# Down projections of three pairs of cms chunks by seven block products

## The chip, the cores and the metric

One core of a Trainium2 chip runs the whole program in one launch. The metric is the device time of that launch in microseconds (us). The engines are TensorE (PE, matmuls; PEld is its weight load), VectorE (DVE), ScalarE (ACT), GpSimd (POOL) and SyncE (SP), whose queue issues nearly all DMA transfers. Each engine works through its own list in order; between engines only semaphores set the order.

## The reference, cut to what matters

The input x is [4 batches, 512 tokens, 512 features] in float32. Two layers follow, each a conditioning block and a small adapter with a norm. The part that the change touches is the cms block of the conditioning block:

```python
attn_out = softmax_attention(x) @ Wp + bp                 # [512, 512] per batch
cms_out = gelu(attn_out @ cW1 + cb1) @ cW2 + cb2          # 512 -> 2048 -> 512
cms_out = cms_out + target_embed
concat = jnp.concatenate([attn_out, cms_out], axis=-1)
modifier = gelu(concat @ mW1 + mb1) @ mW2 + mb2           # 1024 -> 2048 -> 512
out = jnp.clip(x + cms_out + modifier, 0.0, 1.0)
```

After it comes the adapter (down to 256, gelu, up to 512, residual, layer norm).

## The kernel before, in words

**Rounds, chunks and slots.** The batches are taken two at a time, so two layers make four rounds. Activations lie transposed, features on the 128 partitions and the 512 tokens of a batch along a row; a tile is 128 x 512. The 2048 hidden features are cut into 8 chunks of 256 (2 tiles). A round is attention, then 16 slots, then the adapter. Slots 0 to 7 are the cms chunks, slots 8 to 15 the mod chunks. In slot n the up projection of chunk n runs beside the down projection of chunk n-1.

**Three matmuls for one.** Every factor is split into a high part in the reduced format fp32r and a low part, the rest. A product is hi x hi, hi x lo, lo x hi: three matmuls (lines 615 to 617, `tile`). The high part is a copy on ScalarE (`split_hi` L955 for weights, `hidden_hi` L1103 for hidden tiles), the low part a subtraction on VectorE (`split_lo` L1321, `hidden_lo` L1517). Weights go from `stage` (three buffers, filled by SP's DMAs) to `ring`, which TensorE reads.

**Seven block products.** An up projection is a product of a 2x2 block matrix of weights (feature half by hidden tile) with a 2x2 block matrix of operands (feature half by batch). It is done by seven block products Q1 to Q7 instead of eight (a Strassen-Winograd scheme). The sums of weight blocks that it needs (S1 to S4) are made by GpSimd in the stage buffer (`sums`, L550 to L555, 128 x 256 each); the operand sums T1 to T4 are made once. ScalarE copies Q1 and Q5 aside (`take`), VectorE combines (`combine`, L1504), ScalarE applies gelu (L1098) with the bias.

**Down projections.** In slots 9 to 15 the mod down projections are done by seven products too. Their hidden operand sums T1, T3, T2, T4 are made by GpSimd (`hidden_sum`, L562 to L574, 128 x 512). In the cms slots they are plain: `down` runs 8 tiles (batch by output tile) of 2 parts each, and VectorE adds each tile out of PSUM to `pc` (`down_add`, L1489 for the first chunk with the bias, L1493 after that).

**What sets the order.** Each engine's order in a slot is written out by hand: `mlp` for TensorE, `slot` for ScalarE and for VectorE, a loop for GpSimd, and the order of loads for SP. The up weights of the cms chunks (part "A", split in two groups of 4 and 3 blocks) are staged in buffers 0 and 1 in turn, the down weights (part "D") in buffer 2. A load waits until VectorE has split what the buffer held before.

Of the kernel before, what the change touches and what calls it, by code (L numbers as in the profile page):

```python
# [9 lines left out]
P = 128  # L10
D = 512
T = 512
KT = D // P
# [9 lines left out]
BLK = 256  # L23
# [7 lines left out]

BP, CB1, CB2, MB1, MB2 = 0, KT, KT + HID // P, 2 * KT + HID // P, 2 * KT + 2 * HID // P
# [7 lines left out]
LASTS = (CH - 1, SLOTS - 1)  # L40

# [17 lines left out]
UP_ORDER = ((Q1, Q5, Q6, Q2, Q7, Q4, Q3), (Q1, Q5, Q6, Q2, Q3, Q7, Q4))  # L59
# [5 lines left out]
FIRST_DRAIN = (Q1, Q5, Q6, Q4)  # L65

# [14 lines left out]

RING_A, RING_C, RING_DQ = ring_of("A"), ring_of("C"), ring_of("D")
# [15 lines left out]
HID_SUMS = (T1, T3, T2, T4)  # L98
CMS_T = {T1: 2, T2: 3, T3: 4, T4: 5}
# [14 lines left out]

def seven(n):

    return CH <= n < SLOTS - 1


def amid(n):  # L120

    return CH < n < SLOTS - 1
# [14 lines left out]
DOWN_BEFORE, ROUND_DOWNS = counts(lambda n: PRODUCTS if seven(n) else GROUP * KT)  # L137
HID_BEFORE, ROUND_HIDDEN = counts(lambda n: PRODUCTS if seven(n) else 4)
ROUND_HSUMS = len(HID_SUMS) * (SLOTS - 1 - CH)

SPLIT = ((0, 1, 2, 3), (0, 3, 1, 2))
# [6 lines left out]
def weight_stream():  # L148
# [18 lines left out]
    def down(r, n):  # L167
        pieces.append(((r, "D", n), 2))
        ops.append((r, "D", n))

# [9 lines left out]
    for r in range(ROUNDS):  # L180
# [4 lines left out]
        for n in range(CH):  # L185
            if n and n - 1 not in LASTS:
                down(r, n - 1)
            up(r, n + 1, 0)
            if n in LASTS:
                down(r, n)  # L190
            up(r, n + 1, 1)
# [26 lines left out]
for piece_key, stage_at in PIECES:  # L218

    stage_loads[stage_at] += 2 if piece_key[1] in ("A", "C") else 1  # L220
    STAGE_NTH[piece_key] = stage_loads[stage_at]
    STAGE_FREE[piece_key] = LAST_OP[stage_held[stage_at][-1]] if stage_held[stage_at] else N_FOLD
    stage_held[stage_at].append(piece_key)

SUMMED = []
for sum_r in range(ROUNDS):
    for sum_n in range(1, CH):
        SUMMED.append((sum_r, "A", sum_n))
    SUMMED += [(sum_r, "A", CH), (sum_r, "C", CH)]
# [8 lines left out]
def build(nc, x_t, codes, roles, fold_w, cms_w, mod_w, ada_w, vecs, avecs, out):  # L238
# [3 lines left out]
    with ctx:  # L242
# [18 lines left out]
        vc = place("vc", [P, XTILES, T], F32R)  # L261
        pc = place("pc", [P, GROUP, KT, T], F32, at=vc_at + HI_AT[T3] * tile_bytes)
# [6 lines left out]
        stage = [place(f"stage{n}", [P, STAGE_BLOCKS, BLK]) for n in range(3)]  # L269
        fold_staging = place("fold_staging", [P, 4, PIECE], F32, at=stage_at)  # L270
# [90 lines left out]
        def staged(key):  # L361

            first, n = PARTS[key[1]][key[3]] if len(key) == 4 else (0, 4)
            return stage[STAGE_OF[key[:3]]][:, first:first + n, :]

        def ring_part(key, h):

            if len(key) == 4:
                at, n = RING_GROUP[key[1], key[3]], PARTS[key[1]][key[3]][1]
            else:  # L370
                at, n = RING_D if key[1] == "D" else PLAIN_RING[key[1]], 4
# [8 lines left out]

        def added_at(r, n, b, m):

            return seven_down_at(r, n, LAST_DRAIN[b, m // 2 * 2]) if seven(n) else plain_down_at(r, n, b, m)
# [7 lines left out]
        def prod_at(r, n, q):  # L391
            return r * ROUND_PRODUCTS + PROD_BEFORE[n] + UP_ORDER[amid(n)].index(q) + 1

# [22 lines left out]
        def raw_free(r, n, tile):  # L416

            if seven(n - 1):
                return operand_at(r, n - 1, (T1, T4, T3, T2)[tile])
            return hidden_at(r, n - 1, tile)  # L420

        def hsum_at(r, n, blk):
            return r * ROUND_HSUMS + len(HID_SUMS) * (n - CH) + HID_SUMS.index(blk) + 1
# [11 lines left out]
        def _(sp):  # L435
# [33 lines left out]

            def load_ada(r, b, q):  # L470
# [18 lines left out]
            for r in range(ROUNDS):  # L489
                load((r, "P"), cms_w[2 * (r // 2) * CH, :, :])  # L490
                load_up(r, 1)
                load_down(r, 0)
# [7 lines left out]
                for n in range(1, SLOTS):  # L500
# [9 lines left out]
                    if n < CH:  # L510
                        load_down(r, n)
                load_ada(r, 0, 1)
# [10 lines left out]
        def _(pool):  # L523
# [18 lines left out]
            def sums(key):  # L542

                s, done, at = stage[STAGE_OF[key]], SUM_AT[key], DOWN_AT if key[1] == "D" else UP_AT
# [5 lines left out]
                pool.tensor_tensor(part(S1), part(S2), part(A22), ALU.add).then_inc(sums_ready, 1)  # L550
                pool.tensor_tensor(part(S3), part(S2), part(A11), ALU.add).then_inc(sums_ready, 1)
# [23 lines left out]

            def residual(r, batch):
# [10 lines left out]
            for r in range(ROUNDS):  # L587
                for n in range(1, CH + 1):
                    sums((r, "A", n))
# [19 lines left out]
        def _(pe):  # L609
# [172 lines left out]
            def up(r, n, q):  # L782
                if q == Q1:
                    pe.wait_ge(w_lo, W_AT[r, "A", n, 0])
# [41 lines left out]
            def down(r, n, b):  # L826
                if b == 0:
# [4 lines left out]
                for m in range(KT):  # L832
# [4 lines left out]
                    elif n:  # L837
                        pe.wait_ge(added, plain_down_at(r, n - 1, 1, m))
                    tile(bank[4 + m][:, :],
                         [(ring[:, 0, (RING_D * BLK + k * D + m * P):(RING_D * BLK + k * D + (m + 1) * P)],  # L840
                           ring[:, 1, (RING_D * BLK + k * D + m * P):(RING_D * BLK + k * D + (m + 1) * P)],
                           ph_hi[:, MC * b + k, :], ph_lo[:, MC * b + k, :]) for k in range(MC)],
                         down_done,
                         (lambda k: pe.wait_ge(h_lo, hidden_at(r, n, k))) if b == 0 and m == 0 else None)

# [9 lines left out]
            def mlp(r):  # L855
                for n in range(SLOTS):
                    if n == 0:
                        up_plain(r)
                    elif n == CH:
                        up_parted(r)  # L860
                    elif n < CH:
                        for q in (Q1, Q5, Q6, Q2, Q7):
                            up(r, n, q)
                        down(r, n - 1, 0)
                        if n in LASTS:
                            down(r, n - 1, 1)
# [944 lines left out]
```

## Time and profile before

| | us |
|---|---|
| median of 3 runs | 2169.54 (2168.88 to 2170.97) |
| profiled execution, own time | 2169.18 |
| its span, first to last instruction | 2167.5 |
| TensorE busy | 2107.3 (97%), 9256 matmuls |
| VectorE busy | 1548.4 (71%) |
| ScalarE busy | 1042.0 (48%) |
| GpSimd busy | 646.2 (30%) |
| granted TensorE clock, mean | 0.998 |

Busy time is an average over stages with different limits. The span is one profiled execution; the time of a run has some 1.7 us around it. Matmuls overlap, so the mean time of one in a group (about 0.39 us) is not what one costs; that is read from the distance between starts. A wait is idle time of an engine before an instruction, put down to what released it last.

### The profile page before, as it was taken

The numbers are of one execution on the slowest core, as the hardware profiler recorded it, in microseconds if no ns is written. First come the engines' busy times: TensorE is split into PE (matmuls) and PEld (weight loads), VectorE is DVE, ScalarE is ACT, GpSimd is POOL, SyncE is SP. The second block draws the span as 40 slices with busy tenths as digits, with TensorE's granted clock in tenths as the row PEclk, the third lists the DMA queues.
The fourth block names the chain that finished last, engine by engine and source line by source line (L and its number), as shares of the span: only waits on it lengthen the run. The fifth ranks groups of instructions, "written<-read, shape, count | busy, mean of one in ns | idle before, by whom it ended". The sixth has DMA issues, their size and how long they took to land.

```text
span 2167.5 us, 24870 instructions
## 1 busy us (share of the span) xinstructions
PE 2107.3 (97%) x9256; PEld 1724.2 (80%) x9256; DVE 1548.4 (71%) x1923; ACT 1042.0 (48%) x1527; POOL 646.2 (30%) x644
## 2 busy tenths in 40 slices
PE   8999998999999998999999999899999999999997
PEld 6888886888878886888877888688887888778884
DVE  4366678776867668876776766977686865887776
ACT  5264445544446444544554544444454644354444
POOL 1001147453001116655000111854400011475420
PEclk9999999999999999999999999999999999999999
DMA  8101111112302111112312111121130311112111
GB/s 302 40 10 59 59 49 49 54 45 74 111 20 88 59 59 29 59 59 59 117 39 88 39 59 54 44 59 59 41 125 20 107 40 59 49 49 59 59 59 39
DMA packets 124615, 138.02 MB, mean 64 GB/s; under 512 B 5824, under 2 KB 100032, under 8 KB 123600
## 3 DMA queue, kind: packets, MB, share of 16 engines
q1 hardware_dynamic: 122912, 130.05, 18.8%
q10 hardware_dynamic: 1232, 6.29, 0.7%
q8 instruction: 74, 1.21, 0.2%
q14 instruction: 45, 0.37, 0.1%
q0 software_dynamic: 352, 0.11, 0.1%
HBM read 123.84 MB, written 12.58 MB: 63 GB/s over the span
## 4 chain that ended last, share of the span: by engine, by line
PE 83%; DVE 11%; ACT 3%; issue 2%; DMA 2%; SPq 0%; ACTq 0%; DVEq 0%
PE bank L615 27%; PE bank L617 27%; PE bank L616 27%; DVE ring L1321 2%; DVE vc L1363 2%; DMA fold_staging<-fold_w 1%; DVE pc L1493 1%; ACT ring L955 1%; DVE lsum L1695 1%; DVE xa L1358 1%; ACT raw L1098 0%; PE bank L923 0%; DVE xs L1700 0%; DVE xs L1653 0%; DVE xs L1685 0%
## 5 line engine op out<-in xcount | busy, mean ns | idle before, releaser
L550 POOL TENSOR_TENSOR stage<-stage 128x256 f32<-128x256 f32 x120 | 112.6, 938 | 1120.4 <-DMA stage<-cms_w 903.5
L1321 DVE TENSOR_TENSOR ring<-stage,ring 128x1024 fp32r<-128x1024 f32 (+1 forms) x312 | 365.1, 1181 | 103.8 <-ACT ring L955 103.5
L615 PE MATMUL bank<-ph_hi,ring 128*128 128x512 f32 x1048 | 410.6, 392 | 5.3 <-issue 2.4
L617 PE MATMUL bank<-ph_hi,ring 128*128 128x512 f32 x1048 | 407.9, 389 | 0.0
L616 PE MATMUL bank<-ph_lo,ring 128*128 128x512 f32 x1048 | 407.9, 389 | 0.0
L615 PE MATMUL bank<-xa,ring 128*128 128x512 f32 x1016 | 396.2, 390 | 5.7 <-DVE ring L1321 2.8
L617 PE MATMUL bank<-xa,ring 128*128 128x512 f32 x1016 | 395.3, 389 | 0.0
L616 PE MATMUL bank<-xa,ring 128*128 128x512 f32 x1016 | 395.3, 389 | 0.0
L955 ACT ACTIVATE ring<-stage 128x1024 fp32r<-128x1024 f32 (+1 forms) x312 | 296.3, 970 | 111.3 <-PE bank L617 78.3
L615 PEld LDWEIGHTS bank<-ph_hi,ring 128*128 128x128 f32 x1048 | 196.7, 188 | 53.7 <-issue 7.2
L616 PEld LDWEIGHTS bank<-ph_lo,ring 128*128 128x128 f32 x1048 | 196.8, 188 | 40.8 <-issue 0.7
L617 PEld LDWEIGHTS bank<-ph_hi,ring 128*128 128x128 f32 x1048 | 196.7, 188 | 40.8
L615 PEld LDWEIGHTS bank<-xa,ring 128*128 128x128 f32 x1016 | 190.7, 188 | 48.4 <-DVE ring L1321 7.9
L1517 DVE TENSOR_TENSOR ph_lo<-raw,ph_hi 128x512 fp32r<-128x512 f32 x312 | 213.7, 707 | 17.4 <-ACT ph_hi L1103 17.3
L617 PEld LDWEIGHTS bank<-xa,ring 128*128 128x128 f32 x1016 | 190.7, 188 | 39.6
L616 PEld LDWEIGHTS bank<-xa,ring 128*128 128x128 f32 x1016 | 190.7, 188 | 39.6
L615 PE MATMUL bank<-vc,ring 128*128 128x512 f32 x512 | 201.0, 393 | 16.9 <-DVE vc L1363 10.7
L617 PE MATMUL bank<-vc,ring 128*128 128x512 f32 x512 | 199.4, 389 | 0.0
L616 PE MATMUL bank<-vc,ring 128*128 128x512 f32 x512 | 199.3, 389 | 0.0
L1493 DVE TENSOR_TENSOR pc<-bank,pc 128x512 f32<-128x512 f32 x224 | 152.2, 688 | 60.6 <-PE bank L617 60.3
L1103 ACT ACTIVATE ph_hi<-raw 128x512 fp32r<-128x512 f32 x144 | 88.0, 629 | 200.2 <-PE bank L617 198.5
L1504 DVE TENSOR_TENSOR raw<-bank,snap 128x512 f32<-128x512 f32 x112 | 77.1, 688 | 144.5 <-PE bank L617 140.3
(159 smaller groups left out, 3187.0 us busy)
## 6 DMA issues: line engine op xcount, KB each, us to landing
stage<-mod_w SPq DMA_DIRECT2D x128, 256.0 KB, 3.3
stage<-cms_w SPq DMA_DIRECT2D x36, 512.0 KB, 3.6
stage<-mod_w SPq DMA_DIRECT2D x32, 512.0 KB, 4.8
stage<-cms_w SPq DMA_DIRECT2D x56, 256.0 KB, 4.2
fold_staging<-fold_w SPq DMA_DIRECT2D x16, 512.0 KB, 5.4
stage<-folded SPq DMA_DIRECT2D x16, 512.0 KB, 4.6
stage<-ada_w SPq DMA_DIRECT2D x16, 512.0 KB, 3.5
folded<-pc ACTq DMA_DIRECT2D x4, 1024.0 KB, 7.2
```

Of the source, the lines that this page charges most:

```text
L550: pool.tensor_tensor(part(S1), part(S2), part(A22), ALU.add).then_inc(sums_ready, 1)
L615: pe.matmul(dst, lh, rh, start=start and n == 0, stop=False, skip_group_check=not start)
L616: pe.matmul(dst, lh, rl, start=False, stop=False, skip_group_check=not start)
L617: done = pe.matmul(dst, ll, rh, start=False, stop=n == last, skip_group_check=not start)
L955: act.activation(ring_part(key, 0), staged(key), ACT.Copy).then_inc(w_hi, 1)
L1103: act.activation(ph_hi[:, tile, :], raw[:, tile, :], ACT.Copy).then_inc(h_hi, 1)
L1321: dve.tensor_tensor(ring_part(key, 1), staged(key), f32(ring_part(key, 0)), ALU.subtract).then_inc(w_lo, 1)
L1358: dve.tensor_tensor(xa[:, 8 + 4 * b + k:8 + 4 * b + k + 2, :], src[:, b, k:k + 2, :], f32(xa[:, 4 * b + k:4 * b + k + 2, :]), ALU.subtract ...
L1363: dve.tensor_tensor(block_lo(t, blk, j, n), src, f32(block_hi(t, blk, j, n)), ALU.subtract).then_inc(lo_sem, 1)
L1493: done = dve.tensor_tensor(acc, src, acc, ALU.add)
L1504: dve.tensor_tensor(raw[:, to, :], bank[BANK[q]][:, :], snap[:, 0, :], ALU.add).then_inc(combined, 1)
L1517: done = dve.tensor_tensor(ph_lo[:, at, :], src, f32(ph_hi[:, at, :]), ALU.subtract)
```

## The change

The first six cms chunks are taken as three pairs (0,1), (2,3), (4,5). The down projection of a pair is one block product: output half by chunk for the weights, chunk by batch for the hidden tiles, each block now two tiles deep, done by seven products of 12 matmuls. Products Q1, Q5 (and from the pair before, Q4 and Q2) run in the slot of the odd chunk, Q3, Q6, Q7 in the slot of the even chunk after it; so an odd slot has four and an even slot three (slot 1 has two). Chunks 6 and 7 keep the plain form, both now in slot 7. The rest of the diff serves this:

- The pair's weights are a new part "E": four DMAs of 256 KB into a buffer that spans stage 1 and 2, four sums of 128 x 512 by GpSimd, four splits (1024, 512, 1024, 1024 elements). The up weights "A" of the cms chunks all go through stage 0.
- GpSimd makes the hidden sums T1, T3, T2, T4 for two tiles each (8 per pair); 14 hidden operand tiles are split per pair instead of 8. The raw hidden tiles of odd chunks (`raw_odd`) and part of the operands lie in `vc`, which is free in this stage.
- VectorE adds seven results of 1024 elements per pair (`pair_add`) instead of sixteen of 512.
- The up products of slots 2 to 6 take the order Q5, Q1, Q6, Q2, Q3, Q7, Q4, slot 1 has Q1 before Q5.
- `slot` is replaced on each engine by `pair_odd`, `pair_even` and `cms_last` (slot 7).

The core of the diff:

```diff
+PAIR_AT = {A11: 0, S1: 1, A12: 2, A22: 3, S2: 4, S3: 5, S4: 6}
+PAIR_PARTS = ((0, 2), (6, 1), (2, 2), (4, 2))
+PAIR_RING_GROUP = (4, 11, 14, 4)
+PAIR_ORDER = (Q1, Q5, Q3, Q6, Q7, Q4, Q2)
+PAIR_SPLIT = ((B11, 0), (B11, 1), (T1, 0), (T1, 1), (B21, 0), (B22, 0), (B22, 1), (T3, 0), (B21, 1), (T2, 0), (T3, 1), (T2, 1),
+              (T4, 0), (T4, 1))
-        pieces.append(((r, "A", n), n % 2 if n < CH else 0))
+        pieces.append(((r, "A", n), 0))
# SP
+            def load_pair(r, n):
+                sp.wait_ge(w_lo, STAGE_FREE[r, "E", n])
+                for c, blocks in ((n - 1, (PAIR_AT[A11], PAIR_AT[S4])), (n, (PAIR_AT[A12], PAIR_AT[A22]))):
+                    src = cms_w[2 * (r // 2 * CH + c) + 1, :, :].rearrange("p (k m n) -> p k m n", k=2, m=2)
+                    for m, to in enumerate(blocks):
+                        sp.dma_start(stage_pair[:, to, :].rearrange("p (k n) -> p k n", k=2), src[:, :, m, :]).then_inc(stage_in[1], 16)
-                load_down(r, 0)
+                load_pair(r, 1)
# GpSimd
+                    if n % 2 and paired(n):
+                        pair_sum(r, i, T1, 0)
+                        pair_sum(r, i, T1, 1)
+                        sums((r, "A", n + 1))
+                        for j in range(2):
+                            pair_sum(r, i, T3, j)
+                            pair_sum(r, i, T2, j)
+                    elif n % 2 == 0:
+                        pair_sum(r, i - 1, T4, 0)
+                        pair_sum(r, i - 1, T4, 1)
+                        sums((r, "A", n + 1))
+                        if paired(n):
+                            sums((r, "E", n + 1))
# TensorE
+            def pair_product(r, i, q):
+                blk, at = OPERAND[q], RING_E[q] * BLK
+                pe.wait_ge(w_lo, W_AT[r, "E", 2 * i + 1, PAIR_GROUP[q]])
+                pe.wait_ge(h_lo, pair_split_at(r, i, blk, 1))
+                before = {Q6: Q1, Q7: Q6, Q4: Q7, Q3: Q5, Q2: Q3}
+                if q in before:
+                    pe.wait_ge(added, pair_down_at(r, i, before[q]))
+                elif i:
+                    pe.wait_ge(added, pair_down_at(r, i - 1, Q4 if q == Q1 else Q2))
...
+            def pair_even(r, n):
+                i = n // 2 - 1
+                up(r, n, Q5)
+                up(r, n, Q1)
+                pair_product(r, i, Q3)
+                up(r, n, Q6)
+                up(r, n, Q2)
+                pair_product(r, i, Q6)
+                up(r, n, Q3)
+                up(r, n, Q7)
+                pair_product(r, i, Q7)
+                up(r, n, Q4)
+            def pair_odd(r, n):
+                i = n // 2
+                for q in UP_ORDER[i > 0 and 2 or 1][:2]:
+                    up(r, n, q)
+                if i:
+                    pair_product(r, i - 1, Q4)
+                up(r, n, Q6)
+                up(r, n, Q2)
+                if i:
+                    pair_product(r, i - 1, Q2)
+                up(r, n, Q3)
+                pair_product(r, i, Q1)
+                up(r, n, Q7)
+                pair_product(r, i, Q5)
+                up(r, n, Q4)
# ScalarE (start of the odd slot)
+                if i:
+                    split_hi((r, "A", n, 1))
+                else:
+                    split_hi((r, "E", n, 0))
+                split_hi((r, "E", n, 1))
+                if i == 0:
+                    act.wait_ge(gelu_done, gelu_at(r, 0, 3))
+                take(r, n, Q1, bank[BANK[Q2]][:, :])
# VectorE
+            def pair_even(r, n):
+                i = n // 2 - 1
+                pair_add(r, i, Q5)
+                split_lo((r, "E", n - 1, 3))
+                split_lo((r, "A", n, 1))
+                pair_split_lo(r, i, T3, 0)
+                pair_split_lo(r, i, B21, 1)
+                pair_split_lo(r, i, T2, 0)
+                pair_split_lo(r, i, T3, 1)
+                pair_split_lo(r, i, T2, 1)
+                pair_add(r, i, Q3)
+                pair_split_lo(r, i, T4, 0)
+                pair_split_lo(r, i, T4, 1)
+                if paired(n):
+                    pair_split_lo(r, i + 1, B11, 0)
+                else:
+                    hidden_lo(r, n, 0)
+                split_lo((r, "A", n + 1, 0))
+                pair_add(r, i, Q6)
+                combine(r, n, C12)
+                combine(r, n, C22)
...
+                pair_add(r, i, Q7)
+                split_lo((r, "E", n + 1, 0) if paired(n) else (r, "D", n))
+            def pair_odd(r, n):
+                i = n // 2
+                split_lo((r, "A", n, 1) if i else (r, "E", n, 0))
+                split_lo((r, "E", n, 1))
+                if i:
+                    pair_split_lo(r, i, B11, 1)
+                pair_split_lo(r, i, T1, 0)
+                pair_split_lo(r, i, T1, 1)
+                if i:
+                    pair_add(r, i - 1, Q4)
+                split_lo((r, "A", n + 1, 0))
+                if i:
+                    pair_add(r, i - 1, Q2)
+                combine(r, n, C12)
+                pair_split_lo(r, i, B21, 0)
+                split_lo((r, "E", n, 2))
+                pair_add(r, i, Q1)
+                combine(r, n, C22)
+                pair_split_lo(r, i, B22, 0)
+                pair_split_lo(r, i, B22, 1)
```

`pair_split_lo` is a subtraction of two SBUF tiles (128 x 512), as `hidden_lo`. `pair_add` adds or subtracts a PSUM pair of 128 x 1024 to `pc`, and for the first pair's first four it is two `tensor_scalar` operations with the bias. `pair_sum` is one GpSimd operation on two SBUF tiles, as in `hidden_sum`; it waits for the gelu or the low part that it needs.

## Rows read from the trace of the kernel before

**Rows 1.** Part 1 of the page: busy us (share) x instructions.
```profile
PE 2107.3 (97%) x9256; PEld 1724.2 (80%) x9256; DVE 1548.4 (71%) x1923; ACT 1042.0 (48%) x1527; POOL 646.2 (30%) x644
```
**Rows 2.** Windows: one cms slot, and 28 us of the mod stage.
```profile
core 0: us, PE busy (x) PEld busy (x) DVE busy (x) ACT busy (x) POOL busy (x), PEclk, DMA share, GB/s
207.00:227.40 20.40, 20.40 (x91) 16.90 (x90) 12.58 (x17) 9.55 (x15) 3.17 (x4) 1.00 0.17 53
...
380.00:408.00 28.00, 28.00 (x126) 23.18 (x125) 19.88 (x22) 13.26 (x20) 14.28 (x16) 1.00 0.20 57
```
**Rows 3.** Waits of PE, 130 to 345 us (total us, times, longest).
```profile
PE bank L615 <- DVE ring L1321: 2.7, 4, 1.5
PE bank L615 <- DVE vc L1363: 2.7, 2, 1.7
```
**Rows 4.** Groups of DVE, cms stage of round 0 (busy us, mean ns | idle before).
```profile
L1493 DVE TENSOR_TENSOR pc<-bank,pc 128x512 f32<-128x512 f32 x48 | 32.9, 690 | 15.1 <-PE bank L617 15.1
L1517 DVE TENSOR_TENSOR ph_lo<-raw,ph_hi 128x512 fp32r<-128x512 f32 x28 | 18.8, 688 | 1.5 <-ACT ph_hi L1103 1.5
L1321 DVE TENSOR_TENSOR ring<-stage,ring 128x1024 fp32r<-128x1024 f32 x14 | 17.4, 1249 | 6.1 <-ACT ring L955 6.1
L1504 DVE TENSOR_TENSOR raw<-bank,snap 128x512 f32<-128x512 f32 x13 | 9.0, 690 | 24.3 <-PE bank L617 24.3
L1321 DVE TENSOR_TENSOR ring<-stage,ring 128x768 fp32r<-128x768 f32 x7 | 6.7, 957 | 1.3 <-ACT ring L955 1.3
L1489 DVE TENSOR_SCALAR pc<-bank,cbias 128x512 f32<-128x512 f32 x6 | 4.5, 749 | 1.6 <-PE bank L617 1.6
```
**Rows 5.** Groups of the mod stage, 345 to 540 us.
```profile
L1480 DVE TENSOR_TENSOR xs<-bank,xs 128x1024 f32<-128x1024 f32 x26 | 31.7, 1218 | 12.4 <-PE bank L617 12.4
...
L562 POOL TENSOR_TENSOR raw<-raw 128x512 f32<-128x512 f32 x6 | 7.8, 1296 | 0.0
```
**Rows 6.** Groups of ACT, cms stage of round 0.
```profile
L1103 ACT ACTIVATE ph_hi<-raw 128x512 fp32r<-128x512 f32 x28 | 17.0, 629 | 49.7 <-PE bank L617 49.4
L955 ACT ACTIVATE ring<-stage 128x1024 fp32r<-128x1024 f32 x14 | 14.7, 1057 | 4.0 <-PE bank L617 4.0
```
**Rows 7.** Timeline (start us, us): the same instructions in rounds 0 and 1.
```profile
148.48 1.22 DVE L1413 TENSOR_TENSOR pc<-pc 128x1024 f32<-128x1024 f32 x1
149.62 0.68 DVE L1363 TENSOR_TENSOR xa<-pc,xa 128x512 fp32r<-128x512 f32 x1
...
117.18 0.74 POOL L551 TENSOR_TENSOR stage<-stage 128x256 f32<-128x256 f32 x1
118.82 0.74 POOL L555 TENSOR_TENSOR stage<-stage 128x256 f32<-128x256 f32 x1
...
670.99 1.75 DVE L1413 TENSOR_TENSOR pc<-pc 128x1024 f32<-128x1024 f32 x1
672.66 1.23 DVE L1363 TENSOR_TENSOR xa<-pc,xa 128x512 fp32r<-128x512 f32 x1
...
668.79 1.72 POOL L551 TENSOR_TENSOR stage<-stage 128x256 f32<-128x256 f32 x1
671.74 1.60 POOL L555 TENSOR_TENSOR stage<-stage 128x256 f32<-128x256 f32 x1
```
**Rows 8.** Timeline: issue of an A piece by SP, first sum on it.
```profile
112.22 1.22 SPq L442 DMA_DIRECT2D stage<-cms_w  x2
...
116.49 0.74 POOL L550 TENSOR_TENSOR stage<-stage 128x256 f32<-128x256 f32 x1 [50.17 <-DMA stage<-cms_w]
```
**Rows 9.** Timeline of slot 1: next product starts, gelu of Q2 starts.
```profile
163.72 0.39 PE L615 MATMUL bank<-xa,ring 128*128 128x512 f32 x1
...
163.92 0.69 ACT L1098 ACTIVATE raw<-bank,vec 128x512 f32<-128x512 f32 x1 [0.78 <-PE bank L617]
```
**Rows 10.** Chain of waits, 100 to 220 us: TensorE after a gap.
```profile
112.84 0.50 PE bank L615
113.34 0.23 PE bank L616
```

More of the change, by code:

```diff
@@ L184, in weight_stream @@
         plain(r, "P", 0)
[L185 to L191 removed]
+        up(r, 1, 0)
+        ops.append((r, "A", 1, 1))
+        for n in range(1, CH - 1):
+            if n > 1:
+                if n % 2 == 0:
+                    ops.append((r, "E", n - 1, 3))
+                ops.append((r, "A", n, 1))
+            if n == 1:
+                pair_first(r, 1)
+            if n % 2:
+                ops.append((r, "E", n, 1))
+            up(r, n + 1, 0)
+            if n % 2:
+                ops.append((r, "E", n, 2))
+            elif paired(n):
+                pair_first(r, n + 1)
+            else:
+                down(r, n)
+        ops.append((r, "A", CH - 1, 1))
+        staged_up(r, CH)
+        ops.append((r, "A", CH, 0))
+        down(r, CH - 1)
+        ops += [(r, "C", CH, 0), (r, "A", CH, 1), (r, "C", CH, 1)]
         up(r, CH + 1, 0)
@@ L509, in _ @@
                         load_up(r, n + 1, "C")
-                    if n < CH:
+                    if n < CH and not paired(n):
                         load_down(r, n)
+                    elif n % 2 == 0 and paired(n):
+                        load_pair(r, n + 1)
                 load_ada(r, 0, 1)
@@ L844, in down @@
                          (lambda k: pe.wait_ge(h_lo, hidden_at(r, n, k))) if b == 0 and m == 0 else None)
+            def pair_product(r, i, q):
[7 more added lines that the diff above has]
+                    pe.wait_ge(added, pair_down_at(r, i - 1, Q4 if q == Q1 else Q2))
+                two = pair[int(q in (Q5, Q3, Q2))]
+                for j in range(2):
+                    tile(two[:, j, :], [(ring[:, 0, at + k * BLK + j * P:at + k * BLK + (j + 1) * P],
+                                         ring[:, 1, at + k * BLK + j * P:at + k * BLK + (j + 1) * P],
+                                         pair_hi(blk, k), pair_lo(blk, k)) for k in range(2)],
+                         down_done if j else None, start=q in (Q1, Q5, Q2))
@@ L1593, in slot @@
-                up_lo(r, n + 1, 1)
-                if not last:
-                    for m in range(1, KT):
-                        down_add(r, n - 1, 1, m)
+                for m in range(KT):
+                    down_add(r, n - 1, 1, m)
+                hidden_lo(r, n, 3)
+                split_lo((r, "C", n + 1, 0))
+                hidden_lo(r, n, 1)
+                combine(r, n, C12)
+                hidden_lo(r, n, 2)
+                split_lo((r, "A", n + 1, 1))
+                split_lo((r, "C", n + 1, 1))
```

379 lines of the change are left out of this document (278 added, 101 removed).

## Prediction

> **What bounds the kernel now.** I read the busy table first: TensorE is busy 97% of the span over 9256 matmuls, VectorE 71%, GpSimd 30% [rows 1]. Then the windows, stage by stage. One cms slot (an up projection of one chunk and the down projection of the chunk before, 90 matmuls) takes 20.40 us with TensorE busy for all of it, at a granted clock of 1.00; so one matmul costs 20.40/90 = 0.2267 us. VectorE is busy 12.58 us and GpSimd only 3.17 us in that slot [rows 2]. Then the waits of TensorE in the first round: what it waits for lies at the end of the cms stage and in the stage after, never inside slots 1 to 6 [rows 3]. So in the stretch that changes TensorE alone sets the time: a matmul less is worth 0.2267 us, and any wait put in there is paid in full.
>
> **What goes.** A plain down projection is 8 tiles of 2 parts of 3 matmuls, 48; two chunks take 96. A pair by seven block products takes 7 x 2 tiles x 2 parts x 3 = 84. 12 matmuls less, 3 pairs, 4 rounds: 144 x 0.2267 = **32.6 us less** on TensorE if nothing waits. The slots become 66 (slot 1), 78 (even: three products, 17.7 us) and 90 (odd: four, 20.4 us); slot 7 grows from 138 to 162.
>
> **What the other engines get, per pair of slots.** VectorE: 7 adds of 1024 elements out of PSUM instead of 16 of 512 (7 x 1.22 = 8.5 us for 16 x 0.69 = 11.0), 14 low-part subtractions instead of 8 (9.7 for 5.5), weight splits of 14 blocks instead of 8 for the down projection (3 x 1.25 + 0.69 = 4.4 for 2.5), the A splits (4.4) and four combines (2.8) as before: 29.8 us where it was 25.2 [rows 2, 4, 5]. The first pair's four first adds are two operations of 0.75 each, 0.3 us more apiece [rows 4]. ScalarE: 14 copies of 0.63 for 8, and 4.0 us of splits for 2.1 [rows 6]; about 25 us of 38, no bound. GpSimd: beside 8 sums of 256 elements (8 x 0.74) now 4 of 512 on the pair's weights and 8 of 512 on the hidden tiles, 1.30 each when undisturbed: 21.5 us where it was 6.3 [rows 2, 5, 7]. DMA: the same bytes, a pair's 1 MB as four transfers of 256 KB behind the next A piece on SP's queue; but A has one buffer now (stage 0), so its load starts only when VectorE has split the piece before. From such an issue to the first sum on it: 116.49 - 112.22 = 4.3 us [rows 8]. At the round's start load_pair(1) stands ahead of the eight output stores on SP, which wait for the norm of the round before; nothing there is late. The gaps at the end of the cms stage [rows 3] are left as they are: their chain is the building of the cms operands, which the diff leaves alone.
>
> **The cost that decides: VectorE against GpSimd.** Rows 7 show the same VectorE instructions in two rounds. In round 0 GpSimd is idle and L1413 takes 1.22, L1363 0.68; in round 1 GpSimd's sums run beside them and they take 1.75 and 1.23, while the sums take 1.72 and 1.60 for 0.74. The times fit turns: at 671.74 L555 stands until about 672.59, when L1413 lets go some 0.15 before its end (672.74), and then needs its own 0.74; L1363, started at 672.66, is held until L555 lets go. So a VectorE operation with both inputs in SBUF (all splits and low parts) and a GpSimd sum take turns, each kept for its duration less 0.15. Adds and combines, with one input in PSUM, keep their 0.69 and 1.22 [rows 4, 5]. The demand on these turns per pair: 22 VectorE operations, 18.5 - 22 x 0.15 = 15.2 us, and 20 GpSimd sums, 21.5 - 3.0 = 18.5: 33.7 of 38.1 us, and it is uneven. A cms slot of before asks for some 6.2 + 3.2 of 20.4, with the same durations.
>
> By the Trainium skill (SBUF — State Buffer, "Who interferes with whom") a VectorE instruction with two SBUF inputs and a GpSimd instruction that reads SBUF exclude each other for the whole instruction. The rows agree with the exclusion and not with its length: the next one gets in some 0.15 us early. By the page's length each of the about seven waits of an even slot would be 0.15 longer: 12 slots x 7 x 0.15, an estimate of 12 us on top of what follows. The sum below goes by the rows.
>
> **An even slot, step by step** (slot 4; S is its start; a TensorE result is seen 0.20 later, 163.92 - 163.72 [rows 9]; VectorE's next operation starts 0.08 before the end of one). TensorE would run Q5, Q1, pair Q3 (from 2.7), Q6, Q2, pair Q6 at 8.16, Q3, Q7, pair Q7 at 13.6, Q4 at 16.3.
> - From the odd slot come late: combine C22 (S - 2.4), gelu of tile 3, its copy (to -0.3), and its low part B22, which stands behind GpSimd's T2,0: to 0.85. Then add Q5 to 1.95.
> - Split E (1.9 to 3.1), T2,1 on GpSimd behind it (to 4.3), split A behind that (to 5.1), T4,0 (to 6.25), low parts T3,0, B21,1, T2,0 (6.1 to 8.0), T4,1 (to 9.2), low part T3,1 (to 9.7), the first sum of the next A (to 10.1), low part T2,1: 10.7. Pair Q6 needs that one. It was due at 8.16: **2.5 us of waiting**, and 0.25 for starting up again, as after the gap at 112.84, where the next matmul comes 0.50 later [rows 10]. Without the turns the same list ends near 7.5.
> - Pair Q7 is then due at 16.4 and needs add Q6, which stands behind the split of the next A. Split A ended at 5.1; load 9.4, three sums 12.1, ScalarE's split 13.2. If the pair's four weight sums come after it, VectorE splits at 14.3 and adds to 16.65: 0.25 of waiting; if they come first, two turns are lost: 18.85, 2.45 of waiting. The 1 MB lands some 3 us behind A by the rate of A itself (512 KB in about 2 of its 4.3 us), 12.5 to 13, and the first such sum is due at about 13: both ends stay, with the start-up 0.5 and 2.7, and I take the middle, **1.6**. In slot 6 no such sums follow: 0.5.
> - In odd slots the last product needs C22, ready 0.3 us before it is due: no wait. Slot 1 (66 matmuls): TensorE is held 0.2 at Q6 by two splits that now precede ScalarE's copy of Q1, and 0.9 at Q4, since split E and the doubled add Q1 precede C22: **1.1**.
>
> Sum per round: 3 x 2.75 + 2 x 1.6 + 0.5 + 1.1 = 13.0; with the ends of the second wait 10.9 and 15.3. Four rounds: 52 (44 to 61), against 32.6. From the profiled execution's own 2169.18 (span 2167.5 and 1.7 around it; the median of the runs is 2169.54, 0.4 more): 2169.2 - 32.6 + 52 = **2188.6 us**, 2181 to 2198.
>
> **The rivals.**
> - *Faster: the turns are absorbed.* If VectorE's list up to T2,1 ends by 8.16, because GpSimd's three sums fall beside the adds out of PSUM (1.13 each) or ScalarE feeds earlier, pair Q6 doesn't wait; the A chain (split A at 4.0, load 8.3, sums 10.8, split 13.1, add 14.2) leaves 0.5 to 0.9 at pair Q7, and slot 1 some 0.4. 12 x 0.7 + 4 x 0.4 = 10: 2169.2 - 32.6 + 10 = 2146.6. For it: the stage with mod weights runs at VectorE 19.88 and GpSimd 14.28 of 28.0 us without a gap [rows 2]. Against it: there the two need 34 us of 28, in an even slot some 16.5 + 12 of 17.7, and nothing of the list can be put off. The point where it decides is the low part T2,1 at 8.16.
> - *Slower by little:* pair Q6 waits, the pair's weights land after the split of A. Per round 3 x 2.75 + 3 x 0.5 + 1.1 = 10.9, or 43: about 2180.
> - *Slower by more:* the turns hold the whole instruction, or the odd slots, whose margin is 0.3, wait too: 0.5 to 1 us in each of slots 3 and 5 and the second wait at its upper end. 61 + 4 to 8: 2202, and by whole instructions some 12 more.
>
> **How the numbers follow.** Forecast 0.40, slower by little 0.18, slower by more 0.08, faster 0.26, something between that and no change 0.08 for half-absorbed turns. A difference of about 0.2% (4.3 us) is what a measurement here can tell from none. Faster: 0.26 and most of a half of the 0.08, 0.29. Same: 0.05. Slower: 0.66. The likeliest's own range is 2181 to 2198; to leave out no more than 2 in 10 the range must reach down into the faster case, half of which lies above 2146, and up into the last: 2146 to 2204.
>
> **What would show it.** Right: TensorE's busy time lower by about 30 us with 9112 matmuls; 12 waits of 2 to 3 us on a low-part subtraction (the product of T2) and further ones on an add; VectorE's splits and low parts in even slots well over 1.25 and 0.69, GpSimd's 512-element sums over 1.30. Wrong: no wait at pair Q6, even slots of 17.7 to 18.5 us. If the waits are on ring splits or on DMA instead, the A buffer and not the turns is the cause.

## The result, and the profile after

The changed kernel takes **2216.63 us** (median of 4 runs, 2214.30 to 2224.03) against 2169.21 (2168.31 to 2170.97) beside it: ratio 1.0224, 95% interval 1.0205 to 1.0243. It is slower, as forecast, but by 47 us instead of 19, and lies above the range. The profiled execution took 2216.34 us. What follows first is the busy line of its page (answers to [rows 1]).

```profile
PE 2107.1 (95%) x9112; PEld 1713.0 (77%) x9112; DVE 1684.3 (76%) x1927; ACT 1098.0 (50%) x1623; POOL 888.0 (40%) x788
```

The 144 matmuls are gone, and TensorE's busy time is the same to 0.2 us. 32.6 us less was expected. So the matmuls that are left took longer, and this is the first sign that a slower clock, not waits alone, is in the loss. Windows of the same trace, as in [rows 2] (the number before the DMA share is the granted clock):

```profile
core 0: us, PE busy (x) PEld busy (x) DVE busy (x) ACT busy (x) POOL busy (x), PEclk, DMA share, GB/s
184.80:189.00 4.20, 4.19 (x10) 3.33 (x11) 4.20 (x5) 1.19 (x2) 4.04 (x5) 0.50 0.23 80
203.60:220.40 16.80, 16.80 (x75) 13.89 (x74) 13.31 (x15) 9.44 (x13) 8.44 (x8) 1.00 0.01 2
662.00:666.00 4.00, 3.96 (x19) 3.87 (x20) 4.00 (x8) 2.67 (x5) 0.00 (x0) 0.60 0.07 28
```

The second row is slot 3, an odd slot: TensorE busy throughout at 1.00, no loss. The first is the product of T2 in slot 2, at clock 0.50, the level of 1.2 GHz. The third is the attention stage of round 1. The five largest waits of TensorE from 130 to 345 us, as in [rows 3] (total us, times, longest):

```profile
PE bank L767 <- issue: 7.4, 3, 2.9
PE bank L767 <- DVE vc L1650: 2.7, 2, 1.7
PE bank L767 <- DVE pc L1882: 1.0, 1, 1.0
PE bank L767 <- ACT raw L1309: 0.9, 1, 0.9
PE bank L767 <- DVE raw_odd L1788: 0.6, 1, 0.6
```

All but the second are new against [rows 3], whose ring splits now come past the window's end. The first row is pair Q6 in slots 2, 4 and 6 (2.87, 2.57 and 2.01 us). The profile found no releaser for it, but VectorE's list shows one, the low part of T2: of the operations on VectorE that pair Q6 needs it is the last. Here are VectorE and GpSimd in slot 2 (start us, us):

```profile
181.83 1.75 DVE L1860 TENSOR_TENSOR vc<-raw,vc 128x512 fp32r<-128x512 f32 x1
183.50 1.21 DVE L1857 SCALAR_TENSOR_TENSOR vc<-raw_odd,vc 128x512 fp32r<-128x512 f32 x1
184.63 1.40 DVE L1877 TENSOR_SCALAR pc<-bank,cbias 128x512 f32<-128x512 f32 x2
185.96 1.85 DVE L1860 TENSOR_TENSOR vc<-raw_odd,vc 128x512 fp32r<-128x512 f32 x2
187.73 1.76 DVE L1860 TENSOR_TENSOR ph_lo<-raw,ph_hi 128x512 fp32r<-128x512 f32 x1
189.41 2.29 DVE L1608 TENSOR_TENSOR ring<-stage,ring 128x1024 fp32r<-128x1024 f32 x1
191.63 1.21 DVE L1882 TENSOR_TENSOR pc<-bank,pc 128x1024 f32<-128x1024 f32 x1
...
181.39 1.65 POOL L710 TENSOR_TENSOR raw_odd<-raw_odd 128x512 f32<-128x512 f32 x1 [1.23 <-DVE vc L1860]
183.00 1.17 POOL L666 TENSOR_TENSOR stage<-stage 128x256 f32<-128x256 f32 x1
...
187.22 1.72 POOL L666 TENSOR_TENSOR stage_pair<-stage_pair 128x512 f32<-128x512 f32 x1
188.90 1.72 POOL L667 TENSOR_TENSOR stage_pair<-stage_pair 128x512 f32<-128x512 f32 x1
190.70 2.16 POOL L669 TENSOR_TENSOR stage_pair<-stage_pair 128x512 f32<-128x512 f32 x1
```

The last link of T2 (L1857) ends at 184.71 and pair Q6 starts at 184.81. The operations with both inputs in SBUF, 0.68 and 1.25 us undisturbed, take 1.75, 1.21, 1.76 and 2.29 here, while the adds out of PSUM keep 1.21 and 0.70. In VectorE's list, between that last link and the add of pair Q6, stand the low part of the next B11 and the split of the next A, each in turns with a pair's weight sum. They push the end of the add of pair Q6 (L1882) to 192.84.

The same lines show how long each holds the other off. GpSimd's sum of 181.39 ends at 183.04; the low part of 181.83 ends at 183.58, so its own 0.68 began at 182.90, 0.14 before the sum's end. For all 83 low parts of this execution that were held, that lead is 0.13 to 0.14.

The loss per even slot can be read from the starts of matmuls: from the first of pair Q3 to the first of pair Q4 in the next slot are 78, 17.68 us. The stretch takes 23.67, 23.28 and 22.71 in round 0, and over the four rounds the loss beyond 17.68 is 5.65 in slot 2, 5.46 in slot 4 and 5.32 in slot 6 on average (the last has 1.1 of slot 7's own in it).

The second place is the attention stage of rounds 1 to 3. Before the change, then after it:

```profile
643.00 1.82 DVE L1706 TENSOR_SCALAR xs<-xs,avec 128x512 f32<-128x512 f32 x4
...
650.89 1.97 PE L654 MATMUL bank<-ident,pc 128*128 128x128 f32 x16 [0.99 <-DVE pc L1340]
```

```profile
649.84 1.29 POOL L666 TENSOR_TENSOR stage_pair<-stage_pair 128x512 f32<-128x512 f32 x1 [0.23 <-DMA stage_pair<-cms_w]
651.09 1.29 POOL L667 TENSOR_TENSOR stage_pair<-stage_pair 128x512 f32<-128x512 f32 x1
...
651.98 3.99 DVE L2063 TENSOR_SCALAR xs<-xs,avec 128x512 f32<-128x512 f32 x4
...
662.04 3.48 PE L806 MATMUL bank<-ident,pc 128*128 128x128 f32 x16 [3.16 <-DVE pc L1627]
```

The norm's scale and shift, four operations with one SBUF input, takes 3.99 us for 1.82 while GpSimd adds the first pair's weights. The softmax behind it is late by 2.17, so the transposes wait 3.16 for 0.99, and then run at half clock, 3.48 for 1.97. That is 3.7 us a round. By the Trainium skill (SBUF — State Buffer, "Who interferes with whom") a tensor_scalar can enter a mode in which it and GpSimd exclude each other. The trace agrees with the exclusion, 1.82 becomes 3.99; which mode the operations ran in it does not show.

### The profile page after: what moved, and what is told of

Read it like the earlier page. It is cut to its first block, busy times and chain, and to the rows that moved or that the text cites. A ratio compares the mean times of both kernels' runs of the same rounds, so it can differ in the third digit from the quotient of the medians.

```text
span 2214.5 us, 24902 instructions
## 1 busy us (share of the span) xinstructions
PE 2107.1 (95%) x9112; PEld 1713.0 (77%) x9112; DVE 1684.3 (76%) x1927; ACT 1098.0 (50%) x1623; POOL 888.0 (40%) x788
## 4 chain that ended last, share of the span: by engine, by line
PE 82%; DVE 11%; issue 4%; ACT 2%; DMA 0%; ACTq 0%; DVEq 0%
PE bank L767 27%; PE bank L769 27%; PE bank L768 27%; DVE vc L1650 2%; DVE ring L1608 2%; DVE pc L1775 1%; DVE lsum L2052 1%; ACT ring L1166 1%; DVE xa L1645 1%; ACT raw L1309 1%; PE bank L806 1%; DVE xs L2063 1%; PE bank L1134 0%; DVE xs L2057 0%; DVE xs L2010 0%
## 5 line engine op out<-in xcount | busy, mean ns | idle before, releaser
L767 PE MATMUL bank<-vc,ring 128*128 128x512 f32 x704 | 284.9, 405 | 54.2 <-issue 29.9
L1166 ACT ACTIVATE ring<-stage 128x1024 fp32r<-128x1024 f32 (+1 forms) x288 | 271.2, 963 | 130.4 <-PE bank L769 65.3
L767 PE MATMUL bank<-ph_hi,ring 128*128 128x512 f32 x808 | 317.2, 393 | 5.4 <-issue 2.4
L768 PE MATMUL bank<-ph_lo,ring 128*128 128x512 f32 x808 | 314.5, 389 | 0.0
L769 PE MATMUL bank<-ph_hi,ring 128*128 128x512 f32 x808 | 314.5, 389 | 0.0
L769 PE MATMUL bank<-vc,ring 128*128 128x512 f32 x704 | 281.3, 400 | 0.0
L768 PE MATMUL bank<-vc,ring 128*128 128x512 f32 x704 | 280.7, 399 | 0.0
L767 PEld LDWEIGHTS bank<-vc,ring 128*128 128x128 f32 x704 | 136.0, 193 | 96.6 <-issue 45.0
L767 PEld LDWEIGHTS bank<-ph_hi,ring 128*128 128x128 f32 x808 | 151.6, 188 | 43.9 <-issue 7.2
L769 PEld LDWEIGHTS bank<-ph_hi,ring 128*128 128x128 f32 x808 | 151.7, 188 | 31.6
L768 PEld LDWEIGHTS bank<-ph_lo,ring 128*128 128x128 f32 x808 | 151.7, 188 | 31.5 <-issue 0.7
L1801 DVE TENSOR_TENSOR ph_lo<-raw,ph_hi 128x512 fp32r<-128x512 f32 x216 | 150.6, 718 | 19.9 <-ACT ph_hi L1314 19.7
L1309 ACT ACTIVATE raw<-raw,vec 128x512 f32<-128x512 f32 x100 | 70.9, 720 | 187.4 <-DVE raw L1788 181.1
L1767 DVE TENSOR_TENSOR xs<-bank,xs 128x1024 f32<-128x1024 f32 x104 | 126.7, 1218 | 45.0 <-PE bank L769 44.8
```

What stands on the lines that cost most here:

```text
L767: pe.matmul(dst, lh, rh, start=start and n == 0, stop=False, skip_group_check=not start)
L768: pe.matmul(dst, lh, rl, start=False, stop=False, skip_group_check=not start)
L769: done = pe.matmul(dst, ll, rh, start=False, stop=n == last, skip_group_check=not start)
L1166: act.activation(ring_part(key, 0), staged(key), ACT.Copy).then_inc(w_hi, 1)
L1309: act.activation(raw_of(n)[:, tile, :], src, ACT.Gelu, bias=hidden_bias(r, n, tile % 2), scale=-1.0 if tile % 2 else 1.0).then_inc(gelu_do ...
L1767: done = dve.tensor_tensor(acc, src[:, :, :], acc, ALU.add)
```

## The experiments

Theory: VectorE and GpSimd take turns, and single links in VectorE's list come late. Rivals: the two engines have no time left in any order; the half clock is itself the loss. The first two leave sums out; all others do the whole computation. A difference of 2 or 3 us between two of them is less than their intervals can tell apart.

**1 and 2. Sums filled in.** The first fills with zeros what GpSimd adds up for the pair (weights E and hidden tiles T; a fill of 128x512 took 0.53 us), so products are of other data; the second fills the weights only.

```
-                pool.tensor_tensor(part(S1), a21, ...)
+                if key[1] == "E":
+                    for block in (S1, S3, S2, S4):
+                        pool.memset(part(block), 0.0).then_inc(sums_ready, 1)
+                    return
```

> Left out: the four weight sums and the eight hidden sums of each pair; GpSimd fills the same tiles with zeros instead, which reads nothing from SBUF. Theory of the turns (VectorE operations with two SBUF inputs and GpSimd sums exclude each other): VectorE's list up to the low part of T2 ends before the product is due, so no wait and no half clock in slots 2, 4 and 6, and attention loses nothing in rounds 1 to 3. Left are some 1.1 us in slot 7 and 0.3 in slot 1 of each round: 2169.2 - 32.6 + 6 = 2143 us (2138 to 2150). Rival (the one buffer of A, or ScalarE's order, makes the waits): the waits stay, 2195 us or more.

> Left out: only the four weight sums of each pair (filled with zeros). Theory of the turns: the wait of 2 to 3 us before the product of T2 stays, with half clock after it, since the hidden sums still take turns with VectorE; the loss behind the split of the next A goes, so slots 2 and 4 (6.0 and 5.6 us lost) come down to slot 6 (3.9): 3.8 us a round, 15 in all; the attention loss of 3.7 us in rounds 1 to 3 goes, 11 more: 2216.6 - 26 = 2190 us (2185 to 2196). Rival (the weight sums cost nothing, all comes from the hidden sums): 2211 to 2217 us.

Measured: 2167.73 us with both filled, ratio 0.9983 (0.9973 to 0.9994); 2195.31 with the weights alone, 1.0123 (1.0104 to 1.0141). So 21.3 us hang on the weight sums and 27.6 more on the hidden sums: all of the loss against before is in them. These two don't separate the turns from GpSimd's own time, since a fill is also shorter than a sum (0.53 for 1.29); the longer VectorE operations above and experiment 6 do. The second is as expected. The first misses by 25: TensorE's waits of the whole run say why.

```profile
PE bank L771 <- DVE pc L1886: 15.6, 12, 2.2
...
PE bank L771 <- ACT raw L1313: 3.5, 4, 0.9
```

The wait for T2 is gone (no "issue" of 2 us), as the theory has it, but the add of pair Q6 (L1886 here) is waited for in all 12 even slots: it stands in the list behind the split of the next A. A has one buffer: in slot 2 its load is issued at 178.18, when VectorE has just split the piece before (to 178.15), the first sum on it starts at 182.18, and VectorE splits it from 186.41. The second wait doesn't need the pair's sums to exist. What a second buffer for A would give was not run.

**3. The first pair's weight sums later** (rounds 1 to 3):

```
                 sums((r, "A", 1))
+                if r:
+                    pool.wait_ge(x_final, r * GROUP * KT)
                 sums((r, "E", 1))
```

> GpSimd makes the first pair's weight sums of rounds 1 to 3 only when VectorE has written the last norm output of the round before. Theory: they no longer run beside VectorE's scale-and-shift of the norm (four operations took 3.99 us for 1.82), the TensorE wait before the second transposes falls from 3.16 to about 1.0 and its clock stays at full: 3 x 3.7 = 11 us less, 2205.5 us (2203 to 2209). Rival (the delay comes from the later load and sums of the first A piece): no change, 2216 us.

Measured: 2208.77 us, 1.0182 (1.0164 to 1.0200), 7.9 less than the changed kernel, near the upper end of the band. The scale and shift is back at 1.82 and the wait before the transposes at 0.97, so the cause in the attention stage is shown:

```profile
653.80 1.82 DVE L2065 TENSOR_SCALAR xs<-xs,avec 128x512 f32<-128x512 f32 x4
```

**4. TensorE kept busy** through the wait for T2 with 12 matmuls whose results nothing uses:

```
                 up(r, n, Q2)
+                pe.wait_ge(snapped, snap_at_(r, n, COPY_P5))
+                for again in range(12):
+                    pe.matmul(bank[1][:, :], xa[:, HI_AT[B11], 0:P], xa[:, HI_AT[B11], :], start=True, stop=True)
                 pair_product(r, i, Q6)
```

> 12 more matmuls (2.7 us) into a free PSUM bank before the product of T2 in slots 2, 4 and 6, results unused. Theory (VectorE's chain sets the end of the slot, the half clock only hides a part of the wait behind it): the granted clock stays at 1.00 and the product runs at 0.227 us a matmul, but in slots 2 and 4 TensorE then waits 1 to 2.5 us longer before the product of T3; the gain is some 1.7 us in slot 6 and under 0.5 in the others, 2216.6 - 8 = 2209 us (2205 to 2213). Rival (the half clock itself is the loss, about 6 us a round): 2192 us. Second rival (clock without effect): 2216 us or more.

Measured: 2214.01 us, 1.0204 (1.0185 to 1.0222), 1 above the theory's band and far from the rival's 2192. It is 2.6 less than the changed kernel, which the two intervals can't tell from nothing. The half clock of pair Q6 is not itself the loss. Windows over that product and over the next one in slot 2:

```profile
core 0: us, PE busy (x) PEld busy (x) DVE busy (x) ACT busy (x) POOL busy (x), PEclk, DMA share, GB/s
184.60:187.40 2.80, 2.80 (x14) 2.31 (x14) 2.80 (x5) 1.01 (x2) 2.64 (x4) 1.00 0.51 151
192.10:196.50 4.40, 4.38 (x12) 3.49 (x13) 1.07 (x2) 1.33 (x2) 3.73 (x3) 0.61 0.00 0
```

Pair Q6 now runs at full clock, 2.73 us for 5.26. But pair Q7 then waits 1.84 us for the add of pair Q6, and here, as in one other of the 12 even slots, it falls to the lower clock itself. The waits for that add over the whole run, in the changed kernel and then here:

```profile
PE bank L767 <- DVE pc L1882: 7.4, 7, 2.5
PE bank L767 <- DVE pc L1885: 20.4, 12, 2.5
```

The add sets the slot's end, and the slow product had only stood in front of that wait.

**5. The T2 product later**, in TensorE's order alone:

```
                 up(r, n, Q2)
-                pair_product(r, i, Q6)
                 up(r, n, Q3)
                 up(r, n, Q7)
-                pair_product(r, i, Q7)
+                pair_product(r, i, Q6)
                 up(r, n, Q4)
+                pair_product(r, i, Q7)
```

> Only TensorE's order in the even slots changes: the product of T2 (pair Q6) after Q7, the last one (pair Q7) after Q4. The other engines' lists are those of the changed kernel. Turns theory: the low part of T2, seen at S+10.7 by the timetable, is now due at S+10.9, so the wait before pair Q6 goes; the add of pair Q6 still stands behind the split of the next A, S+18.9, and pair Q7 is due at S+15.0, so slots 2 and 4 wait 3.9 us there with about 1.9 of half clock behind it, slot 6 not. Per round 2 x 5.8 + 1.1 + 1.1 and 3.7 in rounds 1 to 3: 66 us lost of 32.6 gained, 2203 us (2196 to 2210). Rival 1, the two engines' time is what is short: the loss stays, 2212 to 2220. Rival 2, only the wait for T2 costs, the add behind the split of A follows earlier once TensorE does not stand: 2165 to 2175.

Measured: 2261.40 us, 1.0416 (1.0394 to 1.0439), outside every expectation. Its trace in slot 2:

```profile
190.29 2.28 DVE L1608 TENSOR_TENSOR ring<-stage,ring 128x1024 fp32r<-128x1024 f32 x1
192.49 1.21 DVE L1882 TENSOR_TENSOR pc<-bank,pc 128x1024 f32<-128x1024 f32 x1
193.62 1.27 DVE L1788 TENSOR_TENSOR raw<-bank,snap 128x512 f32<-128x512 f32 x2
...
194.95 0.79 PE L767 MATMUL bank<-xa,ring 128*128 128x512 f32 x1 [6.26 <-DVE raw L1788]
```

The wait for T2 is gone, but Q4 came forward past a wait that I had not counted: it needs the combine C22, which stands behind the add of pair Q6, and that behind the split of A. Q4 waits 6.3 us. To test this reading, the two combines alone were moved:

```
+                combine(r, n, C12)
+                combine(r, n, C22)
                 split_lo((r, "A", n + 1, 0))
                 pair_add(r, i, Q6)
-                combine(r, n, C12)
-                combine(r, n, C22)
```

> The kernel with the T2 product later, and on VectorE in even slots the combines C12 and C22 ahead of the split of the next A. With the T2 product later, Q4 waited 6.3, 6.3 and 4.2 us for C22, which stood behind add Q6, and that behind the split of A, which came 1.3 us after VectorE was free. If that list is the cause, C22 now comes right after the low part of B11, about 3.5 to 4 us earlier: Q4 waits about 2.1 in slots 2, 4 and 6, and pair Q7 1.9, 1.9 and 0.5 for add Q6; with the half clock after them 6.5, 6.5 and 4 a round, 1.1 in slots 1 and 7 each, 3.7 in rounds 1 to 3: 2136.6 + 88 = 2225 us (2212 to 2234). Rival, the T2 product later is itself what costs (the turns around it): 2250 to 2265.

Measured: 2225.36 us, 1.0249 (1.0232 to 1.0266), 36 less for two combines moved: the list's order is what cost there. The total is the forecast, its parts are not, so the exact hit is luck. Q4 waits 30.0 us in 12 waits where 25 were expected, pair Q7 6.0 for the add where 17 were, and for gelus TensorE waits 10.9 in 12 places, 3.5 in 4 in the changed kernel.

**6. The gate alone**, in the changed kernel:

```
                         if paired(n):
+                            pool.wait_ge(w_lo, W_AT[r, "A", n + 1, 0])
                             sums((r, "E", n + 1))
```

> The changed kernel with one edit, nothing left out: GpSimd takes up the pair's weight sums only after VectorE has split the next A. Turns theory: in the changed kernel the low part of B11 (1.76 us for 0.69) and the split of A (2.29 for 1.25) stand in turns with those sums, and the add of pair Q6 behind them; with the gate the add comes about 2.5 us earlier. In slot 4 TensorE then no longer waits 1.0 us before pair Q7 with 1.3 of half clock around it, in slot 2 some 0.4 goes; slot 6 has no such sums. 4 x 2.7 = 11: 2206 us (2201 to 2211). Rival 1, the weights land so late that the sums follow the split anyway: 2216. Rival 2, the sums now end too late for the splits of E in the odd slots: above 2220.

Measured: 2203.00 us, 1.0154 (1.0137 to 1.0171), 13.6 less than the changed kernel. In slot 2 the low part of B11 and the split of A are back at their undisturbed durations (0.68 and 1.21 for 1.76 and 2.29), and the sums start behind the split:

```profile
190.47 0.68 DVE L1861 TENSOR_TENSOR ph_lo<-raw,ph_hi 128x512 fp32r<-128x512 f32 x1
191.07 1.21 DVE L1609 TENSOR_TENSOR ring<-stage,ring 128x1024 fp32r<-128x1024 f32 x1
192.21 1.21 DVE L1883 TENSOR_TENSOR pc<-bank,pc 128x1024 f32<-128x1024 f32 x1
...
192.36 1.29 POOL L666 TENSOR_TENSOR stage_pair<-stage_pair 128x512 f32<-128x512 f32 x1 [2.37 <-DVE ring L1609]
```

That the weights land late enough to follow the split anyway, one of the two ends between which I took the middle, is refuted. Not all of the 13.6 is the gate's own: slot 6, which has no such sums, lost 5.32 before the gate and 4.49 with it (with slot 7's 1.1 in both), since fewer products ran at half clock.

**7. All lists reordered.** TensorE's even slots as in 5; the sums of 3 and 6 later; VectorE and ScalarE take T2 ahead of the last B21, the combines and the add of pair Q6 ahead of the split of A, and E's splits in the odd slot; the second group of the next A is split in the even slot already, and in odd slots the combine C22 and the first B22 come ahead of the add of Q1; slot 6's gelu of tile 1 comes ahead of the split of D. What each of these moves gives was not separated. VectorE's even slot, its core:

```
                 pair_add(r, i, Q5)
                 split_lo((r, "E", n - 1, 3))
                 split_lo((r, "A", n, 1))
+                pair_add(r, i, Q3)
                 pair_split_lo(r, i, T3, 0)
-                pair_split_lo(r, i, B21, 1)
                 pair_split_lo(r, i, T2, 0)
                 pair_split_lo(r, i, T3, 1)
                 pair_split_lo(r, i, T2, 1)
-                pair_add(r, i, Q3)
+                pair_split_lo(r, i, B21, 1)
+                combine(r, n, C12)
                 pair_split_lo(r, i, T4, 0)
+                combine(r, n, C22)
                 pair_split_lo(r, i, T4, 1)
...
+                pair_add(r, i, Q6)
                 split_lo((r, "A", n + 1, 0))
-                pair_add(r, i, Q6)
-                combine(r, n, C12)
-                combine(r, n, C22)
```

> Nothing is left out; only orders change: on TensorE, in the even slots, the product of T2 after Q7 and the last pair product after Q4; on VectorE and ScalarE T2 ahead of the last B21, the two combines and the add of the pair's Q6 ahead of the split of the next A, the splits of E moved into the odd slot; on GpSimd the pair's weight sums only after the split of the next A, and in rounds 1 to 3 those of the first pair after the attention stage. Turns theory (VectorE and GpSimd take turns on instructions that read SBUF; what is lost is the lateness of single links in one list, not lack of time): the wait before pair Q6 (2.9, 2.6, 2.0 us), the wait before pair Q7 with its half clock, the wait in slot 7 and the 3.7 us of rounds 1 to 3 all go, and the gain of 32.6 us shows but for about 5: 2142 us (2136 to 2152), TensorE busy about 2075. Rival, the two engines have no time left in a pair of slots whatever the order: the waits only change places, 2200 to 2220. Between them, one or two waits of about 2 us left per round with their half clock: 2155 to 2175.

Measured: 2157.06 us, 0.9943 (0.9927 to 0.9960): faster than both kernels, 15 short of what I expected outright, in the band that I gave for one or two waits left. Its waits name them:

```profile
PE bank L767 <- DVE raw_odd L1791: 7.5, 8, 1.0
PE bank L767 <- DVE pc L1885: 6.0, 12, 0.9
```

**8. Two more moves**, for these two waits, and the same without the gate of 6:

```
                 pair_split_lo(r, i, T4, 1)
+                pair_add(r, i, Q6)
                 if paired(n):
                     pair_split_lo(r, i + 1, B11, 0)
                 else:
                     hidden_lo(r, n, 0)
-                pair_add(r, i, Q6)
...
                 pair_split_lo(r, i, B21, 0)
+                combine(r, n, C22)
                 split_lo((r, "E", n, 2))
-                combine(r, n, C22)
```

> The reordered kernel with two more moves on VectorE, nothing left out: in even slots the add of pair Q6 ahead of the low part of the next B11, in odd slots the combine C22 ahead of the split of E. In the reordered kernel TensorE waits for these two 0.89 us in slot 2, 0.84 and 1.01 in slots 3 and 5, 0.3 in slots 4 and 6, with the slower matmuls after them 1.15, 1.17, 1.31, 0.57 and 0.58: 4.8 a round, 19 us. Turns theory (single links in a list): they go, but for a little that moves elsewhere: 2141 us (2137 to 2148). Rival, the engines are full and a wait only changes place: 2152 to 2160.

> The kernel with the two more moves, without GpSimd's wait for the split of the next A ahead of the pair's weight sums. Turns theory: the split of the next A now falls among the weight sums and comes 1 to 2 us later, but in this list nothing that TensorE needs soon stands behind it (the add of pair Q6 went ahead, the next slot needs the split only some 4 us later): the same within 5 us of the kernel with the gate. Rival, the gate is what made the reordered kernel fast: 8 to 25 us more.

Measured: **2146.69 us** (2146.30 to 2147.19), **0.9894** (0.9877 to 0.9911), the fastest version; without the gate 2147.69, 0.9899 (0.9882 to 0.9915), the same. Both are as expected. Its page, and a stretch as long as an even slot, from some 1 us after the start of slot 2:

```profile
PE 2083.7 (97%) x9112; PEld 1693.4 (79%) x9112; DVE 1645.0 (77%) x1927; ACT 1092.7 (51%) x1623; POOL 893.0 (42%) x788
```

```profile
core 0: us, PE busy (x) PEld busy (x) DVE busy (x) ACT busy (x) POOL busy (x), PEclk, DMA share, GB/s
174.60:192.30 17.70, 17.65 (x78) 14.30 (x77) 16.27 (x19) 12.11 (x20) 10.91 (x10) 1.00 0.30 90
```

GpSimd does the same number of instructions as in the changed kernel, and VectorE is as full (16.27 of 17.7), yet TensorE is busy for 17.65. The rival "no time left" falls. The gate was worth 13.6 us in the list where TensorE waited for what stood behind the split of A, and 1.0, less than the two intervals can tell apart, in the list where nothing urgent stands there.

## Why the prediction was right in direction and wrong in size

- **What goes**: right in matmuls, 144 fewer, and the fastest version reaches 22.8 of the 32.6 us in the span. The odd slots run their 90 matmuls without a loss. But the sign that I named for it, TensorE's busy time lower by about 30 us, didn't come (0.2): 0.2267 us a matmul held at full clock only; in the slow products the starts lie 0.43 apart.
- **Pair Q6 behind T2**: the step by turns with 0.15 of early release held: 2.5 us forecast, 2.87, 2.57 and 2.01 measured in round 0, 2.0 to 2.9 over 12 of 12 slots. The same list with turns of the whole instruction would have given some 3.5, and the rival that added 12 us for it stood at some 2214, near the measured time. That is chance: the 0.13 to 0.14 read above is the shorter hold, and the loss lies elsewhere.
- **Pair Q7 behind the add of pair Q6**: the failing term of the sum. I had two ends, 0.5 and 2.7, and took the middle, 1.6. The upper one was right: the sums come ahead of the split of A (experiment 6), and the add ends at 192.84, 19.2 after the slot's start at 173.62, where the upper end had 18.85. With it failed what I put at nothing, TensorE's clock behind the first wait: pair Q6 ran at half clock in 10 of 12 even slots. Read from the starts of matmuls, mean of the four rounds, in us:

| slot | pair Q6 starts late by | slower from there to pair Q7 by | pair Q7 starts late by | slower behind it by | all | forecast |
|---|---|---|---|---|---|---|
| 2 | 2.91 | 1.97 | 0.66 | 0.10 | 5.65 | 2.75 + 1.6 |
| 4 | 2.59 | 0.90 | 1.46 | 0.51 | 5.46 | 2.75 + 1.6 |
| 6 | 2.46 | 1.74 | 0 | 0 | 4.20 | 2.75 + 0.5 |

So the wait that is left before pair Q7 is shorter than I had it: the slow product fills the time until the add. With the clock kept up (experiment 4) the wait takes the product's place, and in slot 6, where I had 0.5, it is then 1.0 on average. In sum, the even slots lost 15.3 a round (without slot 7's part) where the sum had 11.95: 3.36 a round, 13.4 us.
- **"Nothing there is late"**, of the round's start: wrong. I looked at the transfer on SP's queue and not at GpSimd's sums on what it brings. 10.7 us in the trace: 6.3 of waits (9.3 against 3.0 in three rounds) and 4.4 of slow transposes (3.48, 3.63 and 3.19 against 1.97); 7.9 by experiment 3.
- **Slot 7, left out**: Q1 waits 0.87 for a gelu that ScalarE takes up behind a split of D, with the start-up 1.12, four times 4.5. The reordered kernel takes the gelu first and has no such wait.
- **Slot 1**: 1.1 forecast, 1.17 measured.
- **VectorE's list of before**: the terms that I set against 29.8 us add up to 26.2; 25.2 is the busy time of two windows of [rows 2]. Nothing of the forecast hangs on it.

The missed terms are 13.4, 10.7, 4.5 and 0.3: 28.9 on 2188.6 makes 2217.5; 2216.34 was measured in the profiled execution, and 1.2 stays unassigned. The rival "slower by more" had the second wait at its upper end; it put the rest in the odd slots, where nothing was lost. "Faster, the turns are absorbed" was false for these lists, and true for the reordered ones: the point it named, T2 at 8.16, was movable, by moving the product as well as what stands ahead of the low part. "Nothing of the list can be put off" was the wrong sentence there. That its 2146.6 is the time of the fastest version is chance, since that version has other lists.

## What to carry to other kernels

Price a list, not a load: with VectorE at 16.3 of 17.7 us in turns with GpSimd, TensorE was busy for 17.65 once no product stood soon behind a contended operation; with nearly the same work in the first order the kernel took 70 us longer. When a wait is found, ask what else stands behind the same operation, since taking away the first wait showed the next one in experiments 1, 4 and 5. When work is added to an engine that had been idle, look at every stage in which it can now run, and not only at the one that the change is about.

## What the runs showed of the hardware beyond that

- **One and the same wait, two clocks.** After waits of 2.0 to 2.9 us for T2 the product ran at half clock (3.98 to 5.26 us for 2.72) in 10 of 12 even slots of the changed kernel, and with the gate, after waits of the same length, in 3 of 12 (4.41 or 4.42, else 2.84 or 2.85). The first window below is of experiment 6, the second of experiment 2, each over the product of T2 in slot 2 after a wait of 2.89 us. They stand against the window of 184.80 above, at 0.50:

```profile
187.50:190.40 2.90, 2.87 (x13) 2.38 (x14) 2.90 (x4) 1.21 (x2) 2.34 (x3) 1.00 0.40 140
```

```profile
184.80:187.60 2.80, 2.80 (x12) 2.33 (x13) 2.80 (x4) 1.19 (x2) 2.64 (x4) 1.00 0.48 169
```

What decides between the two is open; the products ahead of the wait are the same, in the same order. With the gate, slot 2 lost 4.72, 4.75 and 4.22 in the rounds at half clock and 3.75 in the one at full clock, so such a product costs some 0.8 there, and seven fewer of them are part of the gate's 13.6.
- **An operation with one SBUF input is held as well.** The scale and shift, four of 0.46, takes 3.99 beside GpSimd's sums, while those stay near their own 1.29 (1.29 to 1.35): nearly all of the delay falls on VectorE.
